# The low-rank mixture in one block: next tokens' base beside these tokens' experts, the first base beside the routing, the last 64 hidden rows on two token halves

**Trace summary.** The page is one execution under the profiler, slowest core; times in us unless marked ns, Lnnn a source line. Parts: engine busy times, 40 slices in busy tenths (PEclk is TensorE's granted clock), DMA queues, the critical chain, the costliest instruction groups (busy, mean ns, idle before and its releaser), DMA issues. The chain is left out here.

```text
span 1956.6 us, 27600 instructions
## 1 busy us (share of the span) xinstructions
PE 1723.8 (88%) x9938; PEld 1267.8 (65%) x9939; DVE 962.8 (49%) x1684; ACT 574.1 (29%) x1154; POOL 614.0 (31%) x464
## 2 busy tenths in 40 slices
PE   8899698799999999789978789999988857999995
PEld 5476587467777777657746644454445646999994
DVE  2599688246655556363269722323335943222223
ACT  3322344121111111223325423232323523333330
POOL 0045343005443333047613202333331402333330
PEclk9999799699999999699979869999997957999996
DMA  6100000220000000403320200000004041111114
GB/s 200 33 25 25 0 1 0 70 103 1 1 1 1 1 2 1 170 25 102 111 75 1 83 0 0 1 0 0 0 17 172 2 185 54 36 37 35 38 33 137
DMA packets 35794, 86.90 MB, mean 44 GB/s; under 512 B 5152, under 2 KB 22176, under 8 KB 33216
## 3 DMA queue, kind: packets, MB, share of 16 engines
q1 hardware_dynamic: 28224, 65.31, 9.6%
q0 software_dynamic: 7488, 20.46, 3.4%
HBM read 69.23 MB, written 16.52 MB: 44 GB/s over the span
## 5 line engine op out<-in xcount | busy, mean ns | idle before, releaser
L689 PE MATMUL a_staging<-a_xT,a_M 128*128 128x256 f32 x768 | 171.9, 386 | 4.5 <-DVE a_V L830 3.7
L881 POOL TENSOR_TENSOR a_rotated<-a_U,a_V 128x512 f32<-128x512 f32 x96 | 121.9, 1271 | 140.3 <-DVE a_V L830 140.3
L689 PEld LDWEIGHTS a_staging<-a_xT,a_M 128*128 128x128 f32 x768 | 143.5, 194 | 31.4 <-DVE a_V L830 4.1
L2661 PEld LDWEIGHTS f_up<-f_rows_t,f_w_static 128*128 128x128 f32 x1248 | 147.8, 195 | 1.9
L2661 PE MATMUL f_up<-f_rows_t,f_w_static 128*128 128x128 f32 x1248 | 147.9, 278 | 0.0
L2705 ACT ACTIVATE f_hidden<-f_up,f_w_static 128x128 f32<-128x128 f32 x312 | 88.9, 368 | 178.0 <-PE f_up L2661 178.0
L2672 PE MATMUL f_down<-f_w,f_hidden 128*128 x624 | 141.0, 379 | 0.0
L2672 PEld LDWEIGHTS f_down<-f_w,f_hidden 128*128 128x128 f32 x624 | 115.6, 190 | 14.1
L2252 DVE TENSOR_TENSOR f_eg<-f_gate_p,f_base_gate 128x512 f32<-128x512 f32 x48 | 33.2, 692 | 172.2 <-PE f_up_p L2192 172.2
L2733 DVE COPY f_rows_out<-f_down 128x256 f32<-128x256 f32 x39 | 16.6, 425 | 190.2 <-PE f_down L2672 190.2
L1200 POOL TENSOR_TENSOR a_S<-a_S,a_rc 128x1024 f32<-128x1024 f32 x32 | 60.3, 1902 | 154.9 <-DVE a_rc L1157 154.9
(11 more groups left out here) (360 smaller groups left out, 3805.0 us busy)
## 6 DMA issues: line engine op xcount, KB each, us to landing
f_w<-in_f_w SPq DMA_DIRECT2D x8, 1028.0 KB, 14.5
f_rows_back<-f_results SPq DMA_DIRECT2D x16, 512.0 KB, 7.4
f_w<-in_f_w SPq DMA_DIRECT2D x8, 1024.0 KB, 11.9
a_raw<-in_a_raw SPq DMA_DIRECT2D x8, 768.0 KB, 4.5
a_raw<-in_a_raw SPq DMA_DIRECT2D x8, 576.0 KB, 4.7
f_rows<-f_xn SPq DMA_DIRECT2D x8, 512.0 KB, 2.9
f_raw<-in_f_w SPq DMA_DIRECT2D x8, 384.0 KB, 3.3
f_w_expert<-in_f_we SPq DMA_DIRECT2D x1, 2816.0 KB, 10.9
```

Of the source, the lines that this page charges most:

```text
L689: ins = nc.tensor.matmul(self.STG[:, i % 2, ab * SQ:(ab + 1) * SQ], self.M[:, k, ab, ch * P:(ch + 1) * P], xT[:, b % 2, k, :], start=(k == ...
L881: nc.gpsimd.tensor_tensor(QR[:, ch], U[:, u], V[:, u], ALU.add).then_inc(r_done, 1)
L2661: ins = nc.tensor.matmul(PH[:, p, ch * P:(ch + 1) * P], WS[:, p, k * GELU_F + ch * P:k * GELU_F + (ch + 1) * P], XGT[:, p, k * P:(k + 1) * ...
```

**Starting point.**

| | us |
|---|---|
| median of 3 runs | 1962.58 (1961.6 to 1963.94) |
| the profiled execution's own time | 1958.39 |
| its span | 1956.6 |
| TensorE (PE) busy in the span | 1723.8 (88%) |
| VectorE busy | 962.8 (49%) |
| ScalarE busy | 574.1 (29%) |
| GpSimd busy | 614.0 (31%) |

**Reference program.**

```python
def _L2_ffn_ref(x, Wg, Wu, Wd, Wr, Ag, Bg, Au, Bu, Ad, Bd):
    B, S, D = (4, 256, 256)
    DFF = 704
    E, K, R = (8, 2, 16)
    SCALING = 32.0 / 16.0
    xf = x.reshape(-1, d)
    gate_base = xf @ Wg.T
    up_base = xf @ Wu.T
    base_out = jax.nn.silu(gate_base) * up_base @ Wd.T
    router_logits = xf @ Wr.T
    probs = jax.nn.softmax(router_logits.astype(jnp.float32), axis=-1)
    topw, topi = jax.lax.top_k(probs, K)
    expert_w = jnp.sum(jax.nn.one_hot(topi, E, dtype=x.dtype) * topw[..., None], axis=1)

    def expert_step(acc, params):
        Ag_e, Bg_e, Au_e, Bu_e, Ad_e, Bd_e, we = params
        g_lora = xf @ Ag_e.T @ Bg_e.T * SCALING
        u_lora = xf @ Au_e.T @ Bu_e.T * SCALING
        h = jax.nn.silu(gate_base + g_lora) * (up_base + u_lora)
        d_delta = h @ Ad_e.T @ Bd_e.T * SCALING
        return (acc + d_delta * we[:, None], None)
    ...
    return (base_out + acc).reshape(b, s, d)
```

**Modification.**

- The mixture layer's routing, low-rank inputs and main loop become one block. TensorE computes the first three base chunks of token block 0 and two low-rank inputs while VectorE routes, and the other base chunks between the masks. In the main loop the base of token block b+1 is computed beside the experts of token block b (base results wait in rings of 7 and 8); the last down products and the weighing of a token block lie inside the next one's first two chunks. All loops are unrolled.
- In the last chunk the 64 hidden rows are worked as two halves of 256 tokens, on partitions 0 to 63 and 64 to 127; VectorE, ScalarE and GpSimd see 256 columns there. The expert down product keeps 128 rows, with zeros, once for each half.
- The masks come from 32-row products, four row groups for four groups of 128 tokens.
- In all three mixtures the logits are computed after the transposes, with the router's weights (padded to 32 columns) as the stationary side and 512 tokens moving, four token blocks in four column groups; a copy and 4 transposes bring them back to tokens.
- In the second mixture the block of the transposes no longer waits for the experts' weights.
- In the second attention the score maps are computed at the end of the folding instead of at its start, two heads on two row groups; `scores` starts after half of its input; the residual add of the row before last (`tail`) moves into the middle of the rotary products.

```diff
@@ -525,8 +526,9 @@
                     def load(n):
                         sp.dma_start(raw[:, n % RAW, :], d["a1_raw"][n]).then_inc(loaded[n % RAW], 16)
 
-                    sp.dma_start(qkr[:], d["a1_qkr"]).then_inc(q_loaded, 16)
                     for n in range(NPAIR):
+                        if n == RAW:
+                            sp.dma_start(qkr[:], d["a1_qkr"]).then_inc(q_loaded, 16)
                         if n >= RAW:
                             sp.wait_ge(f_ready, n - RAW + 1)
                         load(n)
...
+                        pe.wait_ge(q_loaded, 16)
+                        pe.wait_ge(m_copied, 4 * NPAIR)
+                        for j in (0, 2, 4, 6, 1, 3, 5, 7):
                             for ab in range(2):
-                                at, at4 = half * 64, quarter * 32
-                                nc.tensor.matmul(GP[at:at + 64, j, ab, :], qr[:, ab, head, 0:64], kr[:, head, :],
-                                                 start=True, stop=True)
-                                ins = nc.tensor.matmul(GP[at4:at4 + 32, NPAIR + j // 2, ab, :], qr[:, ab, head, 64:96],
-                                                       kr[:, head, :], start=True, stop=True)
-                    ins.then_inc(g_ready, 1)
+                                for i in range(2):
+                                    h = (i + j) % 2
+                                    r, at = slice(h * C, (h + 1) * C), i * 64
+                                    ins = nc.tensor.matmul(GP[at:at + 64, 4 * (j % 2) + j // 2, ab, :], qr[r, ab, j, 0:64],
+                                                           kr[r, j, :], start=True, stop=True)
+                            if j >= 6:
+                                ins.then_inc(g_ready, 1)
+
+                    def narrow_map():
+
+                        pe.wait_ge(g_copied, 1)
+                        for j in range(NPAIR):
+                            for ab in range(2):
+                                for i in range(2):
...
                             for q in range(2):
                                 for o in range(2):
                                     for h in range(2):
@@ -602,7 +613,9 @@
                         value_side(n)
                         if n:
                             values(n - 1)
+                    wide_map()
                     values(NPAIR - 1)
+                    narrow_map()
 
                 @block.vector
...
@@ -641,6 +650,11 @@
                         if n >= 2:
                             act.wait_ge(v_ready, 2 * (n - 1))
                         nc.scalar.activation(NP[:, n % 2, :], self.TR[:, n % 2, :], ACT.Copy).then_inc(f_copied, 1)
+                    for i in range(3):
+                        act.wait_ge(g_ready, i + 1)
+                        out = self.G[:, i:NPAIR:2] if i < 2 else self.G[:, NPAIR:]
...
@@ -717,9 +731,10 @@
                         ins.then_inc(q_filled, 1)
 
                     def scores(b):
-                        pe.wait_ge(q_copied, 2 * b + 2)
                         for t in range(2):
                             for j in range(NPAIR):
+                                if t == 0 and j % 4 == 0:
+                                    pe.wait_ge(q_copied, 2 * b + 1 + j // 4)
                                 ins = nc.tensor.matmul(self.SC[:, t, j * P:(j + 1) * P], QP[:, j, t * P:(t + 1) * P],
                                                        self.BD[:, b, :], start=True, stop=True)
                             ins.then_inc(scored, 1)
...
@@ -819,6 +834,8 @@
                     def products(b):
                         for i in range(NCH):
                             n, u = NCH * b + i, i % 2
+                            if i == 3 and b >= 2:
+                                tail(b - 2)
                             q = self.STG[:, u, :].rearrange("p (a s) -> p a s", a=2)
                             tr = self.trig[:, self.TYPES[i]]
                             dve.wait_ge(r_filled, n + 1)
@@ -861,8 +878,6 @@
                     normalize(1)
                     for b in range(NB):
                         products(b)
-                        if b >= 2:
-                            tail(b - 2)
                         if 1 <= b and b + 1 < NB:
                             normalize(b + 1)
                         shift(b, 0)
...
-                    gate, PL = logits
-                    if b == 0:
-                        pe.wait_ge(c.router_loads, 64)
-                    pe.wait_ge(copied, b + 1)
-                    for t in range(2 * b, 2 * b + 2):
-                        for k in range(KC):
-                            nc.tensor.matmul(PL[:, t, :], XT[:, k, t * P:(t + 1) * P], gate[:, k, :],
-                                             start=(k == 0), stop=(k == KC - 1))
+                def products():
+
+                    gate = logits[0]
+                    pe.wait_ge(c.router_loads, 64)
+                    pe.wait_ge(copied, NB)
+                    for k in range(KC):
+                        for q in range(NBLK):
+                            ins = nc.tensor.matmul(PQ[EW * q:EW * q + EW, :], gate[:, k, :],
+                                                   XT[:, k, q * TB:(q + 1) * TB], start=(k == 0), stop=(k == KC - 1))
+                    ins.then_inc(quarters_ready, 1)
+
+                def turn_logits():
+                    pe.wait_ge(quarters_copied, 1)
+                    for i in range(TPB):
+                        ins = nc.tensor.transpose(logits[1][:, i].rearrange("p q n -> p (q n)"),
+                                                  LT[:, i * P:(i + 1) * P], c.ident[:])
+                    ins.then_inc(turned, 1)
 
                 before_pe(pe)
...
                     ins.then_inc(filled, 1)
-                    if logits and b:
-                        products(b - 1)
                 if logits:
-                    products(NB - 1)
+                    products()
+                    turn_logits()
...
                                              ACT.Copy).then_inc(copied, 1)
+                if logits:
+                    act.wait_ge(quarters_ready, 1)
...
     def pe(self, pe, part):
 
         if part == 0:
+            if self.loaded:
+                pe.wait_ge(self.loaded, 16 * 3)
             self.up(pe, 0, 0)
             self.up(pe, 0, 1)
...
-
-            transpose_x(c, "f1", XT, rows=XN, logits=(c.gate1, PL), loads=load)
+        def load_shared(sp):
+            for t, n in ((W1, "w1"), (W3, "w3"), (W2, "w2")):
+                sp.dma_start(t[:], d[f"f1_{n}"]).then_inc(shared_loaded, 16)
+
+        def load_experts(sp):
+            for t, n in ((WE, "we"), (WD, "wd")):
+                sp.dma_start(t[:], d[f"f1_{n}"]).then_inc(experts_loaded, 16)
+
+        with nc.psum_tensor("f1_logits", [P, TPB, NBLK, EW], F32) as PL:
+            transpose_x(c, "f1", XT, rows=XN, logits=(c.gate1, PL), loads=load_experts, first_loads=load_shared)
 
             def first_rows(token_at):
...
@@ -1908,6 +1960,7 @@
                 @block.tensor
                 def _(pe):
                     credit(pe, y_copied, 2)
+                    pe.wait_ge(experts_loaded, 16 * 2)
 
                     def turn(g, i, q):
...
+class LowRank:
+
+
+
+
+    CH, R, BASE_RING, HIDDEN_RING = 6, 16, 7, 8
...
+    def load(self, sp):
+        for t, n in ((self.WG, "wg"), (self.WU, "wu"), (self.AA, "a"), (self.spread, "spread"), (self.BB, "b"),
+                     (self.AD, "ad"), (self.WD, "wd"), (self.BD2, "bd")):
+            sp.dma_start(t[:], self.d[f"f2_{n}"]).then_inc(self.loaded, 16)
...
+        sb = lambda n, s: ctx.enter_context(self.nc.sbuf_tensor(f"f2_{n}", s, F32))
+        ps = lambda n, s: ctx.enter_context(self.nc.psum_tensor(f"f2_{n}", s, F32))
+        sem = lambda n: self.c.sem(f"f2_{n}")
+        self.router = Router(self.c, ctx, "f2", self.logits[:].rearrange("p (q i) e -> p q i e", q=NBLK),
+                             renorm=False, into=(self.comb, None))
+        self.CT, self.LOW = sb("comb_t", [P, TB]), sb("low", [P, 2, 2, TB])
+        self.TM, self.WM = sb("low_masked", [P, 2, 2, NB * SQ]), sb("weights", [P, 2, NB * SQ])
+        self.BG, self.BU = sb("base_gate", [P, self.BASE_RING, TB]), sb("base_up", [P, self.BASE_RING, TB])
+        self.HB, self.HBS = sb("base_h", [P, self.HIDDEN_RING, TB]), sb("base_s", [P, 2, TB])
...
+    def width(self, ch):
+        return TB if ch < self.CH - 1 else TB // 2
+
+    def products(self, out, w, at, rhs, ch, first, last):
+
+        if ch < self.CH - 1:
+            return self.nc.tensor.matmul(out, w[:, at:at + P], rhs, start=first, stop=last)
+        for h in range(2):
+            ins = self.nc.tensor.matmul(out[h * 64:h * 64 + 64, 0:TB // 2], w[:, at:at + 64],
+                                        rhs[:, h * (TB // 2):(h + 1) * (TB // 2)], start=first, stop=last)
+        return ins
+
+    def pe(self, pe):
+        nc, CH = self.nc, self.CH
+
+        def base(b, ch):
```

(271 more changed lines are left out.)

387 lines of the change are left out of this document (141 added, 246 removed).

**Effect.** Faster: a run takes 6.8% less time than it did.

The changed kernel takes 1831.14 us (median of 4 runs, 1829.19 to 1833.28) against 1963.26 us (1961.6 to 1967.7) for the kernel before: a ratio of 0.9324, 95% interval 0.9305 to 0.9343. It is faster by 132 us, or 6.8%.

What follows compares the result with a forecast made beforehand. TensorE was taken to bound the kernel nearly everywhere the change acts. Gains of 59 + 14 + 10 + 10 = 93 us, less some 8 us of new waits, gave 85 us: 1877 us, between 1856 and 1900.

Steps and rivals of the forecast that it cites:

- Main cause: Low-rank mixture, bound by TensorE: work removed in the last chunk, idle time filled, low-rank stretch shortened; about 59 us in all.
- 8 us of new waits: Low-rank mixture: new waits between base, copies and masks, some 8 us taken off the summed gain of 93 us.
- Last chunk: Mixture's last chunk: two 64-row halves halve base, expert and base-down work; 4.4 us per token block, 17 us in four.
- Base beside the routing: Mixture, the 12 us from the last logit to the low-rank stretch's start: filled with base work.
- Logits: Third and last mixture: a few wide products, a copy and four transposes, about 6 us against 13.7; 7 us gained each.
- the second mixture's load wait: Second mixture's stretch of transposes and logits, said to be held by loads: not waiting for 5 MB gives about 10 us.
- The folding: Second attention, folding ahead of its main loop: the change there gives about 3 us.
- The attention's main loop: Second attention: transposes waited 13.7 us for VectorE's residual add; moving it, with earlier scores, gives about 7 us net.
- The strongest way to a slower kernel: Mixture's unrolled block: new waits of about 4 us in each of 24 chunks eat everything, 1975 us; chance of slower 0.02.

**Why the prediction was wrong in its size.**

The forecast was 1877 us, 86 us faster, with a range from 1856 to 1900 us. The kernel takes 1831.1 us, 132 us faster. The direction and the main cause were right; two smaller terms were far too small. The 132 us are, in order of size: 50.1 us for the mixture's new block, some 27 us in the three mixtures' logits and the second one's load wait, 24.9 us for the order and layout of the folding's small products, 17.1 us in the second attention's main loop, and about 6 us of clock in the mixture; the rest of about 7 us is open.

- **Main cause, right.** The forecast said that the low-rank mixture is bound by TensorE and that the gain comes from work removed in its last chunk, from idle time filled and from a short low-rank stretch: 59 us, less 8 us of new waits. With the old mixture blocks put back behind the new logits the kernel took 1881.3 us, so the new block is worth 50.1 us. In the traces TensorE's busy time in it fell by 34.6 us and its idle time by 16.1 us. That 51 and 50 us agree so closely is partly luck: the last chunk gave 5 us less than forecast. Of the 8 us of new waits, 2.6 us are there ahead of the first expert product; another 4.0 us of idle time are left where the last two token blocks are weighed.
- **Last chunk, right mechanism, a bit too large.** For the last chunk, worked as two token halves, 17 us were forecast from halving base, expert and base-down products. With the chunk whole again the kernel took 1843.5 us: 12.4 us. The chunk lasts 6.9 us instead of 10.3 us; 128 by 64 records do overlap in pairs (0.11 us each against 0.221 us), and each of six changes of tile shape in the chunk costs about 0.19 us at full clock, together 1.1 us in each chunk. The forecast counted halved records and put these changes at nothing.
- **Base beside the routing, right.** The forecast filled the idle time during the routing with base products. With TensorE held until the routing was done the kernel took 1840.3 us, 9.1 us more: 7.8 us of idle and 1.8 us of products at half clock after it.
- **Logits, right; the second mixture's load wait, half of the term.** The logits as a few wide products were put at 7 us for each of two mixtures; the stretch of transposes and logits went from 20.4 to 12.1 us in the third and the last mixture's routing became 7.9 us shorter. For the second mixture 10 us were forecast, because loads held the stretch of transposes and logits, and the trace shows 11.0 us up to the first stored rows. The number fits by luck. TensorE worked through that stretch without a pause, 20.3 us, which became 12.1 us by the new logits; the loads held only the end of the block, 6.1 us of idle time that became 0.3. Up to the first shared product these make 14.0 us. Of them 3 us are lost behind it in this trace but not in two others of the same code (the stage took 66.0 us here, 63.1 and 63.3 us there); why is open. Not in the sum was what the short logits do to the clock: the old low-rank blocks ran at clock 0.82 behind them instead of 0.72, 47.3 us instead of 53.9 us. That is some 6 us.
- **The folding, the step that failed.** The new place and layout of its small products (the score maps, 64 by 64 and 64 by 32) were put at 3 us without one row read of them. With the maps as before the kernel took 1856.0 us, so they are worth 24.9 us. They were 128 records at the head of the stage that took 24.3 us, 0.19 us each. Neither their place nor mainly the row groups made them slow: at the same place and at the same half clock, grouped by shape, they took 5.6 us and the kernel 1837.7 us; in the new layout 5.1 us and 1831.4 us. What made them slow is the order: every product of 64 by 64 was followed by one of 64 by 32, and four products in a row went to one column half. Over each change of shape the next record started 0.24 us later, against 0.107 us between two records of one shape on one tile (0.16 us for the first two wide ones behind a change). The run that grouped the shapes also took the column halves in turn; by an estimate from these spacings the changes of shape are 11 to 14 of the 18.7 us and the halves side by side 5 to 8 us, which no run divides. The Trainium skill says on the page "TensorEngine Tiling (Array Packing)", section "Tiling Modes" (Key Properties), that a change of the tiling mode, not merely of the tile, drains TensorE. This case's trace agrees as far as its start times go, 0.24 us over each change.
- **The attention's main loop, mis-sized.** In the second attention's main loop the transposes had waited 13.7 us for the residual add, and the forecast took 7 us net for moving that add and starting the scores earlier, without a working for what it took off. The wait for the add fell to 0.9 us and that before the scores from 5.6 to 0.1 us, the wait of the products ahead of the rotation rose by only 3.7 us, and the loop became 17.1 us shorter (372.5 to 355.4 us; 355.3 to 355.8 us in all six other traces that have this part). No run undid this part alone, so its share is read from the traces.
- **The strongest way to a slower kernel** was some 4 us of new waits in each of 24 chunks. There are none in the chunks: a full one lasts 10.3 us as before, and TensorE is idle 6.5 us in the whole block of 268.9 us.

What was missed adds up to 40 of the 46 us between 86 and 132: 22 us in the folding, 10 us in the attention's main loop, about 6 us of clock in the mixture, 3 us in the three mixtures' logits and load wait, less 1 us in the mixture's block (51 us forecast, 50 measured). The profiled runs differ by 125 us and the medians by 132 us; the profiled execution of the kernel before was 5 us below its median, and the one after 2 us above. That gap of 7 us stays unexplained; the runs of either kernel spread over 4 to 6 us.

**What to carry to other kernels.**

Group TensorE's small products by tile shape, and within a group let them go to the column halves in turn: 64 products of 64 by 64 and 64 by 32 mixed took 24.3 us, in two such groups 5.6 us, with the same operands on the same rows and at the same half clock. A change that touches many places deserves one row of the profile for each place, because the term that no row was read for was wrong by a factor of eight. Where an engine that sets the pace waits for a short serial chain on another (routing, weighing), give it the next independent products; here that took 16 us of idle time out of one layer, and the clock stayed at full through it.

**What was not expected of the hardware.**

- Over a change between a 64 by 64 and a 64 by 32 tile the next record started 0.24 us later at clock 0.50, where two records of one shape on one tile start 0.107 us apart (0.16 us for the first two wide ones behind a change). Between 128 by 64, 128 by 128 and 64 by 128 tiles at full clock a change cost about 0.19 us.
- Weight loads of small tiles overlap with running products on one row group: 64 loads of 223 ns started within 3.3 us, beside 64 product records of 311 ns. The Trainium skill, page "TensorE: Matmul & The Clock Gate", section "The mechanism" (What overlaps and what doesn't), has them overlap only where the row group differs. This trace does not agree; two row groups brought only 0.3 us here (3.6 to 3.3 us).
- Small products on the two column halves of one row group ran side by side: records of 311 ns started 0.007 us apart, which two records of one product on one tile did not (0.11 to 0.16 us).
- A 1 MB load, the first of its stage, took 7.5 to 7.7 us to land on 64 partitions in three traces, and 4.9 us on 128 in the one trace that has it.
- After 7.8 us of idle time TensorE's clock stood at its lower level (1.2 GHz) for four records, 3.75 us, and was then back at 2.4 GHz.
